# The gate's projection copied out of PSUM by ScalarE, and VectorE's work reordered around GpSimd's first burst

### What does this kernel compute?

```python
x = L0_attn_x                                    # 2 x 2048 x 256
x = x + 0.5 * ffn(layernorm(x))
x = x + attn(layernorm(x))                       # the part the change touches
x = x + 0.5 * ffn(layernorm(x))
x = x + 0.5 * binary_ffn(layernorm(x))
x = x + state_space(layernorm(x))
x = x + 0.5 * binary_ffn(layernorm(x))

# attn: 16 heads of 16, chunks (C = 64) in the reference
q = l2norm(x @ Wq) / 4;  k = l2norm(x @ Wk);  v = x @ Wv;  gate = x @ Wg
L = tril(exp(g_i - g_j))                         # g: running sum of the decays
P = strict_tril((beta * k) @ k.T) * L
Ainv = inverse built from P                      # a triangular solve
v = Ainv @ (beta * v);  kcd = Ainv @ (beta * k * exp(g))
for each chunk:                                  # the scan over the state S
    v_new = v_i - kcd_i @ S
    o_i = (q_i * exp(g_i)) @ S + tril(q_i @ k_i.T * L_i) @ v_new
    S = S * exp(g_last) + (k_i * exp(g_last - g_i)).T @ v_new
o = o * rsqrt(mean(o * o) + 1e-5) * norm_w
o = o * gate * sigmoid(gate)                     # silu(gate)
return o @ Wo
```

### Which lines change?

ScalarE reads the gate's half of bank 5 twice: by the first exponential of the sigmoid, and by a new copy into an SBUF tile raw_gate. That copy sends p_v, which now says that the whole of bank 5 has been read, and TensorE waits for p_v instead of p_gate. keep_gate multiplies by the copy. The two other steps of the sigmoid stand behind the second widen. On VectorE the residual's sum add_o (with new_stats, for the first 12 tiles) goes from the end of a slot to the next slot's start, behind new_state, with sum_qk right behind it; no solve step stands between own_heads and new_state of the first half any longer; keep_gate goes from behind solve step 13 to behind step 18. GpSimd's middle_state waits for new_state's result (s_x) instead of own_heads' (s_bm).

```diff
@@ delta_memory
+    M.raw_gate = take("raw_g", DM)
@@ delta_tensor, project_vg
         elif t > 0:
-            pe.wait_ge(S.p_gate, t)
+            pe.wait_ge(S.p_v, t)
@@ delta_tensor, outputs
         if t + LAG_SCAN < NT:
-            pe.wait_ge(S.p_gate, t + LAG_SCAN + 1)
+            pe.wait_ge(S.p_v, t + LAG_SCAN + 1)
@@ delta_scalar
-        a.activation(of_heads(M.VK[t % 6], 0), heads(bank[5][:, 0:DM]), ACT.Copy).then_inc(S.p_v, 1)
+        a.activation(of_heads(M.VK[t % 6], 0), heads(bank[5][:, 0:DM]), ACT.Copy)
...
-    def sigmoid_g(t):
+    def keep_g(t):
         gate = M.gate[t % 9]
         a.wait_ge(S.p_vg, t + 1)
         if t >= 9:
             a.wait_ge(S.o_gate, t - 8)
         own.seq(a.activation(gate, bank[5][:, DM:], ACT.Exp, scale=-1.0))
+        if t > 0:
+            a.wait_ge(S.p_gate, t)
+        a.activation(M.raw_gate, bank[5][:, DM:], ACT.Copy).then_inc(S.p_v, 1)
+
+    def sigmoid_g(t):
+        gate = M.gate[t % 9]
         own.seq(a.activation(gate, gate, ACT.Ln, bias=1.0))
         a.activation(gate, gate, ACT.Exp, scale=-1.0).then_inc(S.p_sig, 1)
...
         at(keep_v, n)
+        at(keep_g, n)
+        at(widen, Z, 1)
         at(sigmoid_g, n)
-        at(widen, Z, 1)
@@ delta_vector
-        v.tensor_tensor(gate, gate, bank[5][:, DM:], ALU.mult).then_inc(S.p_gate, 1)
+        v.tensor_tensor(gate, gate, M.raw_gate, ALU.mult).then_inc(S.p_gate, 1)
...
         at(own_heads, Z, 0)
-        solve(n, 0, 1)
         at(new_state, Z, 0)
-        solve(n, 1, 3)
+        at(add_o, O - 1)
         at(sum_qk, n)
-        solve(n, 3, 6)
+        if O - 1 < AHEAD * BLK:
+            at(new_stats, O - 1)
+        solve(n, 0, 5)
         at(faded_q, n - LAG_FORM)
-        solve(n, 6, 10)
+        solve(n, 5, 10)
...
         at(new_state, Z, 1)
-        solve(n, 12, 13)
+        solve(n, 12, 18)
         at(keep_gate, n)
-        solve(n, 13, 21)
+        solve(n, 18, 21)
...
         at(scale_o, Z)
-        at(add_o, O)
-        if O < AHEAD * BLK:
-            at(new_stats, O)
+    add_o(NT - 1)
@@ delta_gpsimd, middle_state
         g.wait_ge(S.s_e, 2 * t + 1)
-        g.wait_ge(S.s_bm, 2 * t + 1)
+        g.wait_ge(S.s_x, 2 * t + 1)
```

### What did one profiled run look like?

The page is one execution under the profiler, slowest core; times in us unless marked ns, Lnnn a source line. Parts: engine busy times, 40 slices in busy tenths (PEclk is TensorE's granted clock), DMA queues, the critical chain, the costliest instruction groups (busy, mean ns, idle before and its releaser), DMA issues. The chain is left out here.

```text
span 1184.0 us, 38519 instructions
## 1 busy us (share of the span) xinstructions
PE 1005.2 (85%) x15510; PEld 721.5 (61%) x15510; DVE 927.2 (78%) x2432; ACT 604.0 (51%) x1614; POOL 408.4 (34%) x580
## 2 busy tenths in 40 slices
PE   2999977686898989989888887679999896799967
PEld 1888873354555555555565556558888774255546
DVE  3777646349999999999999999527776456899976
ACT  2433326444677777777777775654333262201144
POOL 2667540301221222222222221216665458500047
PEclk9999999788899999999999988879999888899989
DMA  9100005244544445444455543200000023945003
GB/s 251 32 2 1 1 1 174 55 89 100 110 97 107 105 94 110 103 84 105 105 111 111 111 93 76 44 2 1 2 1 1 11 65 87 282 116 170 1 19 125
DMA packets 282626, 93.31 MB, mean 79 GB/s; under 512 B 208977, under 2 KB 275409, under 8 KB 282449
## 3 DMA queue, kind: packets, MB, share of 16 engines
q1 hardware_dynamic: 247056, 84.03, 29.6%
q10 hardware_dynamic: 35392, 6.82, 3.0%
HBM read 56.20 MB, written 30.41 MB: 73 GB/s over the span
## 5 line engine op out<-in xcount | busy, mean ns | idle before, releaser
L1770 DVE TENSOR_TENSOR delta_tmp<-delta_PR 128x130 f32<-128x130 f32 (+12 forms) x416 | 156.4, 376 | 8.9
L1767 DVE TENSOR_TENSOR delta_PR<-delta_PR,delta_tmp 128x130 f32<-128x130 f32 (+12 forms) x416 | 152.5, 367 | 9.3
L1882 POOL TENSOR_TENSOR delta_S<-delta_E,delta_Bm 128x128 f32<-128x128 f32 x32 | 16.9, 527 | 265.3 <-issue 227.4
L1620 ACT ACTIVATE delta_y<-psum 32x128 f32<-32x128 f32 x256 | 68.7, 268 | 60.4 <-PE psum L1455 57.8
L506 POOL TENSOR_TENSOR ffn_H<-ffn_hid,ffn_H 128x512 fp32r<-128x512 f32 x48 | 61.8, 1293 | 57.0 <-DVE ffn_H L472 57.0
L506 POOL TENSOR_TENSOR first_H<-first_hid,first_H 128x512 fp32r<-128x512 f32 x48 | 61.7, 1290 | 52.9 <-DVE first_H L472 52.9
L1636 ACT ACTIVATE delta_wide<-delta_S 32x128 f32<-32x128 f32 x256 | 78.2, 306 | 3.2
L1405 PE MATMUL psum<-delta_MV,delta_KT 32*32 32x128 f32 x2048 | 66.2, 280 | 10.9 <-ACT delta_E L1570 10.9
L438 ACT ACTIVATE first_silu<-psum 128x512 f32<-128x512 f32 x48 | 28.8, 599 | 83.3 <-PE psum L391 83.3
L1421 PE MATMUL psum<-delta_T,delta_pad 128*32 128x128 f32 x2048 | 70.4, 295 | 0.9 <-issue 0.9
L1858 POOL TENSOR_TENSOR delta_VK<-delta_QK,both_eg 128x256 f32<-128x256 f32 x32 | 20.9, 655 | 145.4 <-DVE delta_QK L1703 145.3
(11 more groups left out here) (278 smaller groups left out, 2541.7 us busy)
## 6 DMA issues: line engine op xcount, KB each, us to landing
within_scratch<-delta_PT SPq DMA_DIRECT2D x128, 64.0 KB, 2.0
delta_PR<-within_scratch SPq DMA_DIRECT2D x16, 512.0 KB, 3.8
inverse_scratch<-delta_PR SPq DMA_DIRECT2D x16, 512.0 KB, 3.1
space_T<-taps_scratch SPq DMA_DIRECT2D x8, 1024.0 KB, 5.9
X<-taps_scratch SPq DMA_DIRECT2D x8, 1024.0 KB, 9.0
X<-in_x SPq DMA_DIRECT2D x32, 128.0 KB, 10.1
turned_scratch<-gates_XT SPq DMA_DIRECT2D x16, 256.0 KB, 2.3
delta_xT<-turned_scratch SPq DMA_DIRECT2D x32, 128.0 KB, 2.9
```

Of the source, the lines that this page charges most:

```text
L1620: i = a.activation(dst, heads(bank[6][rows, half * P:(half + 1) * P]), ACT.Copy)
L1767: i = v.tensor_tensor(after, after, t3, ALU.add)
L1770: i = v.tensor_tensor(t3, column.to_broadcast([P, j, n_after]), row.to_broadcast([P, j, n_after]), ALU.mult)
```

### What were the times without the change?

| | |
|---|---|
| median of 3 runs | 1187.23 us (1185.53 to 1190.21) |
| the profiled execution's own time | 1186.16 us |
| its span in the trace | 1184.0 us |
| TensorE matmul busy in the span | 1005.2 us (85%) |
| VectorE busy | 927.2 us (78%) |
| ScalarE busy | 604.0 us (51%) |
| GpSimd busy | 408.4 us (34%) |
| mean granted TensorE clock | 0.942 |

### What did the forecast say?

VectorE's queue was taken to set the slot. A net 0.13 to 0.2 us over 31 slots, 4 to 6 us, plus 3 us of waits, gave about 8 us won: 1179.5 us expected, range 1170 to 1187.

### Faster or slower?

New time over old: 1.0084, so slower.

| | before | after |
|---|---|---|
| median | 1188.72 us (4 runs, 1185.53 to 1190.35) | 1197.99 us (4 runs, 1196.55 to 1198.06) |
| the profiled execution's own time | 1186.16 us | 1198.06 us |
| its span | 1184.0 us | 1195.8 us |
| VectorE busy in the span | 927.2 us | 936.8 us |
| mean granted TensorE clock | 0.942 | 0.917 |

The ratio is 1.0084, with a 95% interval of 1.0058 to 1.0110: slower by somewhat under 1%, outside the range that was forecast, and on the other side.

What follows compares the result with a forecast made beforehand.

Steps and rivals of the forecast that it cites:

- VectorE's queue sets the slot: In the changed stage's slots of about 15.2 us, VectorE is busy 14.06 of 15.20 us, so its queue sets their length.
- TensorE's wait for the gate: TensorE's 30.4 us waiting for VectorE's gate product is mostly not won; VectorE's 2.8 us wait ahead of delta_Bm is.
- delta_X would fall from 415 to 280 ns: On VectorE, delta_X runs ahead of GpSimd's first burst; its mean for 128 columns falls from 415 to some 280 ns.
- GpSimd's first burst would give back 0.38 us a slot: VectorE operations beside the burst lose less to contention, about 0.38 us a slot, against some 0.1 us for its end.
- 0.1 us a slot for delta_X with nothing between it and delta_Bm: On VectorE, delta_X follows delta_Bm with nothing between, which costs 0.1 us a slot.
- 0.05 us a slot for a solve step in place of the gate's product: On VectorE, a solve step instead of the gate's product meets GpSimd's later work, costing 0.05 us a slot.
- The sum: Net gain of 0.13 to 0.2 us a slot over 31 slots, 4 to 6 us; with 3 us of waits, about 8 us.
- ScalarE's copy fits: ScalarE's additional copy, about 0.4 us a slot, has room because ScalarE is busy 12.12 of 15.20 us.
- The strongest way to a slower kernel, 1193 us,: Residual's sum and reduction stretched like solve steps, nothing returned, bubble and later burst cost 0.2 us a slot; slower: 0.08.

### Why was the prediction wrong?

The change made the kernel slower, 1197.99 us against 1188.72 us, where 1179.5 us had been forecast, and the main cause is the new order of VectorE's queue beside GpSimd's first burst (middle_state, fade_second and gate_o, whose last operation multiplies by the gate). It put operations that depend on each other directly behind one another, and it put solve steps under the longest operation of the burst. With that order alone taken back, and the copy and the later product with the gate kept, the kernel took 1189.95 us; with only one solve step put back between own_heads and new_state it took 1190.44 us.

The numbers below for 13 pairs of slots are sums over VectorE's 1174 operations in the steady part of the phase, 26 slots in 411.3 us before and 419.2 us after.

- **VectorE's queue sets the slot.** Right. It is busy for 446.8 of 470 us after the change as it was for 446.5 us before, and what made its queue longer or shorter moved the kernel in the runs.
- **TensorE's wait for the gate, 30.4 us in total, would mostly not be won; VectorE's own wait would, some 3 us.** Right in kind. VectorE's idle time in the 13 pairs went from 3.2 to 1.3 us in one trace and to 2.5 us in the other.
- **delta_X would fall from 415 to 280 ns.** It fell to 292 ns.
- **GpSimd's first burst would give back 0.38 us a slot, less 0.1 us for solve steps at its end.** Wrong, and the larger error: 0.28 us a slot would have taken 7.3 us off the 26 slots, but delta_X and the solve steps of 150 to 210 columns together took 0.9 us more. The prediction counted as a gain the contention that the moved operations escaped, and took the end of the burst as short. But the end of the burst is its longest operation, the product with the gate of 0.80 us. Before, it ran mostly under sum_qk, the squares' sum, whose 0.67 us did not change beside it. Afterwards the squares' sum was over when it began, and a solve step of 168 columns took 0.74 instead of 0.33 us. So delta_X gave back 3.2 us, and the solve steps took 4.1 us. With that product cut to 16 of its 256 columns, VectorE's durations in the 13 pairs fell by 9.8 us and the kernel took 1188.85 us.
- **0.1 us a slot for delta_X with nothing between it and delta_Bm.** The mechanism was right, and the term was too small: 2.6 us for 26 slots, where the distances between operations grew by 6.0 us. It is the larger part of the loss as measured. A direct follower, an operation that waits for the one directly in front of it, costs 0.118 us more than one that does not (0.035 us idle instead of 0.083 us of overlap). The change makes not one of them in a slot but up to three more, 21 instead of 18, because the solve steps that had stood around delta_X and the squares' sum now stand in a row. Counted in the trace there are 552 instead of 488 in 13 pairs. Putting back one step removes 50 of them and made the kernel 7.55 us shorter; in the traces the distances shrank by 4.7 us.
- **0.05 us a slot for a solve step in place of the gate's product beside GpSimd's later work.** Right in kind: the two forms concerned, of 108 and 234 columns, took 2.3 us more in 26 slots, 0.09 us a slot.
- **The sum.** The terms as listed give 0.13 us a slot; none of them leads to the upper value of 0.2 us. Over 31 slots that is 2 us of the gain forecast, and does not account for the miss.
- **ScalarE's copy fits.** It did where the product with the gate stood late enough. With the old place, behind solve step 13, VectorE waited 11.8 us for the sigmoid and the kernel took 1203.5 us. With the new order alone and no copy it took 1215.54 us, as TensorE's wait for the gate grew to 53.6 us. The copy with the later product is what kept the new order from costing more. Without the new order the two won nothing: the ratio was 1.0027.
- **The strongest way to a slower kernel, 1193 us,** had the direction, and with 0.2 us a slot too little of it (the 13 pairs show 0.30 us). Its condition did not come true: the residual's sum and the squares' sum were not stretched (418 ns before and after; 674 and 677 ns). The burst gave nothing back because solve steps met its last operation.

The sum by the traces, for 13 pairs: 6.0 us for distances, 3.8 us for durations, 1.9 us back from waits, 7.9 us in all. The first trace of the changed kernel loses another 6.1 us behind the stage, in phases in which no instruction was changed, with TensorE's clock at half for 58.7 us there instead of 46.2 us, and gains 2.2 us in the rest of the span. A second trace of the same kernel has 0.6 us behind the stage and 9.5 us in the pairs. Its span is nearly the same, 1195.6 and 1195.8 us. So how the loss divides varies from execution to execution. Four runs of the changed kernel lay within 1.5 us, and four more spread from 1195.72 to 1203.49 us; what sets that spread stays open.

TensorE's clock is not the main cause. From 350 to 700 us the granted clock was 0.99 before and 0.92 after. But at the same mean clock over the whole span, 0.926, an execution took 1196.55 us with the whole change, 1188.38 us with the order beside the burst taken back, and 1185.89 us with the product cut short. Whether the clock costs the 0.3% by which the kernel with copy and late product alone stays behind the kernel before was not tried.

On the contention, the Trainium skill's page "SBUF — State Buffer", section "Who interferes with whom", says that a VectorE instruction with two SBUF inputs contends with a GpSimd instruction that reads SBUF, and one with at most one SBUF input outside the two-port modes does not. The trace agrees: the residual's sum, with one input in PSUM, takes 418 ns and the squares' sum 677 ns beside the burst, and solve steps are stretched to more than twice their length. By this rule the choice of what to put beside the burst was right, and what counted was how much of the burst it covers.

On the followers, the Trainium skill's page "VectorE: DVE Perf Modes", section "The DRAIN you can't avoid", says that a semaphore between chained operations costs nothing extra, and that a next operation that is not held starts earlier. In this kernel the second shows, by 0.083 us. From the first this trace differs where the semaphore is that of the operation directly in front, and the measurement decides: a solve step that waits for the step in front of it starts 0.118 us later than an operation without that wait would. A wait for an earlier operation costs nothing that shows: before the change delta_X, which waits for delta_Bm, started at 609.41 us, under the solve step between them, which ended at 609.49 us.

### What carries over to other kernels?

When an in-order queue holds a long dependent chain, independent operations can be worth more singly, one between two steps of the chain, than in a group; before grouping them, count the places where a step follows its own input directly, in both orders, and price each by the difference of start to start from the trace. A shield against another engine's burst has to cover its longest operation, so lay the two timelines over each other with the new starts. And where two parts of a change depend on each other, as the copy and the place of its reader did here, measure them also without the third part.

### What did the runs show of the hardware that was not expected?

- A VectorE operation that does not wait for the one in front starts 0.075 to 0.088 us before that one's end, and a waiting one 0.035 us after it, with operations of 84 to 240 columns in front.
- A solve step that meets GpSimd's product took 0.74 us (168 columns) and 0.78 us (210 columns), against 0.33 and 0.38 us alone. Beside the shorter GpSimd operation that precedes that product, a step of 150 columns took 0.39 instead of 0.32 us. Of 26 steps of one form only a few meet the product, so a form's mean hides both lengths.
- TensorE's granted clock from 350 to 700 us was 0.99 before and 0.92 after, with TensorE busy for 309.6 us of them before and 318.6 us after, the slower stretches included. Before, it paused 21 times from 270 to 740 us, for up to 1.6 us, ahead of the scan's outputs; after, 18 times, for up to 1.7 us, for delta_y. In a stretch with a granted clock of 0.65 the projection of v and the gate took 3.03 us, and 1.98 us in one with 1.00.
